# W1's gradient from the normalised input, multiplied with Wk at the end

**Profiler page.** One profiled execution on the slowest core, in us unless ns is written; L12 is line 12 of the kernel. 1 busy time (PEld: TensorE's weight loads), 2 busy tenths in 40 slices (PEclk: granted clock), 3 DMA queues, 4 the chain that ended last, 5 costly groups with the idle time before them and its releaser, 6 DMA issues.

```text
span 180.7 us, 3144 instructions
## 1 busy us (share of the span) xinstructions
PE 169.3 (94%) x1044; PEld 137.5 (76%) x1044; DVE 139.2 (77%) x544; ACT 96.5 (53%) x169; POOL 26.3 (15%) x37
## 2 busy tenths in 40 slices
PE   6888999998999999999999999999999999999960
PEld 6534466666557388889989999999999998999960
DVE  3899998998765889897485699676889775448692
ACT  3159776768554685447438336636336725436411
POOL 2460000000001444240000115000016000002011
PEclk9999999999999999999999999999999999999996
DMA  5992000000000000000000000100000100000100
GB/s 118 297 337 75 6 0 4 0 0 2 0 0 4 0 2 0 0 4 0 4 0 2 0 4 0 58 0 0 5 0 0 63 0 0 0 4 2 58 29 29
DMA packets 3567, 4.99 MB, mean 28 GB/s; under 512 B 352, under 2 KB 2016, under 8 KB 3552
## 3 DMA queue, kind: packets, MB, share of 16 engines
q1 hardware_dynamic: 3552, 4.81, 8.6%
HBM read 3.76 MB, written 1.05 MB: 27 GB/s over the span
## 4 chain that ended last, share of the span: by engine, by line
PE 77%; DVE 14%; issue 3%; ACT 1%; DMA 1%; POOL 1%; ACTq 0%; DVEq 0%; POOLq 0%
PE bank L383 72%; PE bank L391 4%; DVE stats L928 2%; DVE xn_tok L941 2%; DMA x_tok<-in_x_dram 1%; DVE mv L931 1%; POOL rstd L337 1%; PE bank L574 1%; DVE gate L1155 1%; DVE vpe L936 1%; DVE xnT L1074 1%; DVE alrT L1130 1%; PE bank L561 0%; DVE sig L1005 0%; DVE h1T L970 0%
## 5 line engine op out<-in xcount | busy, mean ns | idle before, releaser
L1208 DVE SCALAR_TENSOR_TENSOR xnT<-bank,w_tok,xnT 128x128 f32<-128x128 f32 x112 | 31.5, 345 | 21.5 <-PE bank L383 20.9
L337 POOL TENSOR_TENSOR rstd<-vpe,minus_half 128x4 f32<-128x4 f32 (+1 forms) x25 | 22.8, 919 | 150.6 <-DVE vpe L936 137.0
L383 PE MATMUL bank<-z_hi,fW_hi 128*128 128x512 f32 (+1 forms) x67 | 28.5, 428 | 0.2 <-ACT z_hi L723 0.2
L383 PE MATMUL bank<-z_hi,fW_lo 128*128 128x512 f32 (+1 forms) x67 | 25.3, 381 | 0.0
L383 PE MATMUL bank<-z_lo,fW_hi 128*128 128x512 f32 (+1 forms) x67 | 25.0, 385 | 0.0
L383 PEld LDWEIGHTS bank<-fW_sb,sig 128*128 128x128 f32 x192 | 23.1, 192 | 0.8
L383 PE MATMUL bank<-fW_sb,sig 128*128 128x128 f32 x192 | 23.4, 275 | 0.0
L862 ACT ACTIVATE sig<-bank,early_sb 128x512 f32<-128x512 f32 x24 | 15.9, 686 | 10.2 <-PE bank L383 10.2
L383 PEld LDWEIGHTS bank<-fW_sb,h1T 128*128 128x128 f32 x160 | 19.3, 192 | 1.1 <-issue 0.4
L383 PEld LDWEIGHTS bank<-fW_sb,k_tok 128*128 128x128 f32 x160 | 19.5, 191 | 0.8
L862 ACT ACTIVATE k_tok<-bank,early_sb 128x512 f32<-128x512 f32 x20 | 13.5, 687 | 11.6 <-PE bank L383 11.6
(11 more groups left out here) (143 smaller groups left out, 276.8 us busy)
## 6 DMA issues: line engine op xcount, KB each, us to landing
fW_raw<-in_fW_dram SPq DMA_DIRECT2D x1, 1024.0 KB, 9.4
x_tok<-in_x_dram SPq DMA_DIRECT2D x3, 256.0 KB, 4.6
out_dram<-xn_tok SPq DMA_DIRECT2D x3, 256.0 KB, 2.5
early_sb<-in_early_dram SPq DMA_DIRECT2D x1, 268.0 KB, 3.5
late_sb<-in_late_dram SPq DMA_DIRECT2D x1, 264.0 KB, 5.1
x_tok<-in_x_dram SPq DMA_DIRECT2D x2, 128.0 KB, 2.6
b_raw<-in_late_dram SPq DMA_DIRECT2D x16, 4.0 KB
out_dram<-xn_tok SPq DMA_DIRECT2D x2, 128.0 KB, 1.9
```

The lines of the kernel that those rows point to most:

```text
L337: pool.tensor_tensor(rstd[:, ln, where], vpe[:, ln, where], minus_half[:, 0:where.stop - where.start], ALU.pow).then_inc(rstd_ready[ln], 1)
L383: return pe.matmul(out_, lhsT, rhs, start=start, stop=stop)
L1208: last = dve.scalar_tensor_tensor(out=y_tok[:, t, :], in0=bank[Y_BANK[m % len(Y_BANK)]][:, i * P:(i + 1) * P], scalar=w_tok[:, t, e:e + 1] ...
```

**Timings so far.**

| | us |
|---|---|
| device time, median of 3 runs (182.44 to 183.13) | 182.47 |
| the profiled execution's own time, and its span | 182.53, 180.7 |
| TensorE busy (share of the span) | 169.3 (94%) |
| VectorE busy | 139.2 (77%) |
| ScalarE busy | 96.5 (53%) |
| mean granted TensorE clock, as a share of the full clock | 0.992 |
| ScalarE copy of one 128 x 128 block out of PSUM, mean | 0.278 |

**Reference program.**

```python
x_n  = layernorm(x)
keys = x_n @ Wk + bk
vals = x_n @ Wv + bv
alr  = 0.1 * sigmoid(x_n @ Wlr + blr)
def lmm(params, h):                   # two residual layers
    for W, b in params:
        h = h + silu(h @ W + b)
    return h
loss(params) = sum(alr * mean((lmm(params, keys) - vals) ** 2, axis=-1))
grads        = grad(loss)(((W1, b1), (W2, b2)))
new          = p * (1 - LR * WD) - LR * g / (sqrt(g * g) + EPS)   # for each p
retrieved    = lmm(new, x_n @ Wq + bq)
x1  = x + layernorm(retrieved)
out = x1 + layernorm(experts(layernorm(x1)))
```

**Change tried.** The normalised input is there token-major from the start. "gw1" now multiplies it with dz1, the step "k" is dropped, and two steps come behind the last "gw1": ScalarE copies the product to SBUF, and TensorE multiplies Wk with it and adds bk times b1's gradient as a product of one row. That row is made by a transpose ("row"), and bk comes as a row by a transfer of its own. The sum for the biases' gradients moves ahead of the wait for W2's gradient.

```diff
@@ -144,6 +144,9 @@
         mv = sb("mv", [P, 5, T, 2])
         vpe = sb("vpe", [P, 5, T])
         rstd = sb("rstd", [P, 5, T])
+        xw1 = sb("xw1", [P, P])
+        gb1_row, bk_row = sb("gb1_row", [1, P]), sb("bk_row", [1, P])
+        bk_row_in = sem("bk_row_in")
         neg_shift = sb("neg_shift", [P, T])
         neg_mean = sb("neg_mean", [P, T])
         minus_half = sb("minus_half", [P, TB])
@@ -182,6 +185,8 @@
         tr_mm, tr_out, q_mm, qT_ready, gw2_mm, gw1_mm, w2n_ready, w1n_ready, bn_ready = (
             sem(n) for n in ("tr_mm", "tr_out", "q_mm", "qT_ready", "gw2_mm", "gw1_mm",
                              "w2n_ready", "w1n_ready", "bn_ready"))
+        xw1_mm, xw1_ready, gbs_ready, gb1_mm, gb1_ready = (sem(n) for n in (
+            "xw1_mm", "xw1_ready", "gbs_ready", "gb1_mm", "gb1_ready"))
 
         rz1_mm, rs1_ready, rh1_done, rz2_mm, rs2_ready, r_done, r_tr = (sem(n) for n in (
             "rz1_mm", "rs1_ready", "rh1_done", "rz2_mm", "rs2_ready", "r_done", "r_tr"))
@@ -202,10 +207,10 @@
 
 
 
-        WAVE = ["dh1", "dz2", "z2", "h1", "n2", "z1", "alr", "gw2", "dz1", "v", "gw1", "k", "n1", "kp", "x", "fw"]
+        WAVE = ["dh1", "dz2", "z2", "h1", "n2", "z1", "alr", "gw2", "dz1", "v", "gw1", "n1", "kp", "x", "fw"]
 
         LAG = {"dh1": -1, "dz2": -1, "z2": 0, "h1": 0, "n2": 0, "z1": 1, "alr": 0, "gw2": -1, "dz1": -1,
-               "v": 1, "gw1": -1, "k": 0, "n1": 1, "kp": 2, "x": 3, "fw": 1}
+               "v": 1, "gw1": -1, "n1": 1, "kp": 2, "x": 3, "fw": 1}
 
         def wave(w):
 
@@ -213,7 +218,7 @@
             if w == NB:
                 last = NB - 1
                 yield from (("dh1", last), ("dz2", last), ("q", 0), ("gw2", last), ("dz1", last), ("q", 1),
-                            ("gw1", last), ("q", 2), ("q", 3))
+                            ("row", 0), ("gw1", last), ("wg1", 0), ("q", 2), ("q", 3))
                 return
             for what in WAVE:
                 b = w + LAG[what]
@@ -223,7 +228,7 @@
         TURNS = [("x", 1), ("x", 2)]
         FIRST_BANK = (7, 5)
         for w in range(NB + 1):
-            TURNS += [step for step in wave(w) if step[0] in ("x", "k", "h1", "dz2", "dz1")]
+            TURNS += [step for step in wave(w) if step[0] in ("x", "h1", "dz2", "dz1")]
 
 
         PARTS = [(TB * b, TB) for b in range(NB - 1)] + [(T - TB, TB // 2), (T - TB // 2, TB // 2)]
@@ -309,6 +314,9 @@
                          fW1.rearrange("e h f -> h e f")).then_inc(fw1_in, 16)
             sp.dma_start(fW2_sb[:].rearrange("p (e h) -> p e h", h=H),
                          fW2.rearrange("e (c f) h -> f (e c) h", f=P)).then_inc(fw2_in, 16)
+            bk_at = early_at["vectors"][0] + BK
+            sp.dma_start(bk_row[:], early[:, bk_at:bk_at + 1].rearrange("p o -> o p"),
+                         allow_slow_non_contiguous=True).then_inc(bk_row_in, 16)
             b2_first, b2_width = late_at["b2"]
             sp.wait_ge(b2_zeroed, 1)
             for first in range(0, P, E):
@@ -467,6 +475,18 @@
                     last = mm(into, left[:, t, :], right[:, t, :], start=(t == 0), stop=(t == T - 1))
                 if b == NB - 1:
                     last.then_inc(done, 1)
+
+            def bias_row():
+                pe.wait_ge(gbs_ready, 1)
+                pe.wait_ge(dh1_done, NB)
+                pe.transpose(bank[6][0:1, 0:P], gbs[:, 0:1], ident[:]).then_inc(gb1_mm, 1)
+
+            def w1_gradient():
+                pe.wait_ge(xw1_ready, 1)
+                pe.wait_ge(gb1_ready, 1)
+                pe.wait_ge(bk_row_in, 16)
+                mm(bank[3][:, 0:P], wk_sb, xw1[:], start=True, stop=False)
+                mm(bank[3][:, 0:P], bk_row[:], gb1_row[:], start=False, stop=True).then_inc(gw1_mm, 1)
 
             def keep_clock(scratch, count):
 
@@ -489,12 +509,12 @@
             steps = {
                 "dh1": dh1_product, "z2": z2_product, "v": v_product, "z1": z1_product,
                 "alr": alr_product, "kp": k_product, "q": q_product, "x": feature_major_x,
-                "k": lambda b: token_major("k", kT, b, kT_ready),
                 "h1": lambda b: token_major("h1", h1T, b, h1_done),
                 "dz2": lambda b: token_major("dz2", dz2T, b, dz2_done),
                 "dz1": lambda b: token_major("dz1", dz1T, b, dz1_done),
+                "row": lambda b: bias_row(), "wg1": lambda b: w1_gradient(),
                 "gw2": lambda b: gradient(bank[0][:, 0:P], h1_tok, dz2_tok, b, "dz2", gw2_mm),
-                "gw1": lambda b: gradient(bank[4][:, 0:P], k_tok, dz1_tok, b, "dz1", gw1_mm),
+                "gw1": lambda b: gradient(bank[4][:, 0:P], xn_tok, dz1_tok, b, "dz1", xw1_mm),
             }
             for w in range(NB + 1):
                 for what, b in wave(w):
@@ -768,6 +788,14 @@
                 act.wait_ge(q_mm, b + 1)
                 copy(cut(qT, b), bank[Q_BANK[b % len(Q_BANK)]][:], qT_ready, bias=col(BQ))
 
+            def bias_row_out():
+                act.wait_ge(gb1_mm, 1)
+                copy(gb1_row[:], bank[6][0:1, 0:P], gb1_ready)
+
+            def w1_gradient_out():
+                act.wait_ge(xw1_mm, 1)
+                copy(xw1[:], bank[4][:, 0:P], xw1_ready)
+
             def alr_out(b):
                 sigmoid(b, alr_mm, bank[1], alrT, blr_b, alr_ready)
 
@@ -788,8 +816,7 @@
             fw1_high(0)
             steps = {
                 "z2": sig2_out, "z1": sig1_out, "alr": alr_out, "kp": kT_out, "q": qT_out, "x": xnT_out,
-                "n1": nsig1_out, "n2": nsig2_out, "fw": fw1_high,
-                "k": lambda b: transposed("k", b, tok(k_tok, b)),
+                "row": lambda b: bias_row_out(), "wg1": lambda b: w1_gradient_out(), "n1": nsig1_out, "n2": nsig2_out, "fw": fw1_high,
                 "h1": lambda b: transposed("h1", b, tok(h1_tok, b)),
                 "dz2": lambda b: transposed("dz2", b, tok(dz2_tok, b)),
                 "dz1": lambda b: transposed("dz1", b, tok(dz1_tok, b)),
@@ -1059,14 +1086,15 @@
                     layer2(w)
             fw1_low(NB - 1)
             dve.wait_ge(late_in, 16)
+            dve.wait_ge(dz1_done, NB)
+            dve.tensor_reduce(gbs[:], gb[:], AX_X, ALU.add).then_inc(gbs_ready, 1)
+            dve.wait_ge(gbs_ready, 1)
             dve.wait_ge(gw2_mm, 1)
-            dve.wait_ge(dz1_done, NB)
-            run(link(dve.tensor_reduce(gbs[:], gb[:], AX_X, ALU.add)))
             second = adam(w2n[:], w2_sb, bank[0][:, 0:P], adam_tmp[:, 0, :], adam_tmp[:, 1, :], w2n_ready)
             biases = adam(bn[:], cols[:, B1:B1 + 2], gbs[:], gb_tmp[:], gb[:, 0, 0:2], bn_ready)
             run(second, biases)
             dve.wait_ge(gw1_mm, 1)
-            run(adam(w1n[:], w1_sb, bank[4][:, 0:P], adam_tmp[:, 2, :], adam_tmp[:, 3, :], w1n_ready))
+            run(adam(w1n[:], w1_sb, bank[3][:, 0:P], adam_tmp[:, 2, :], adam_tmp[:, 3, :], w1n_ready))
 
             def hidden_sum(p):
                 dve.wait_ge(rs1_ready, p + 1)
```

**Effect.** The kernel now needs 0.64% more time.

| kernel | median, us | ratio to the kernel before (95% interval) |
|---|---|---|
| before | 182.57 | |
| changed | 183.89 | 1.0064 (1.0048 to 1.0080) |

A forecast was written before the change was run, and what follows sets the result against it. VectorE, with TensorE close behind, was taken to bound the backward waves. Wave gain (0.6 us) and later W1 update (0.7 to 0.9 us) about cancel; Silu's table load tips it to 1.2 us more: 183.7 us, range 182.8 to 184.3.

The forecast's parts named there:

- The waves: Four backward waves: removing the key transposes gains time only where VectorE waits for the product behind them, about 0.6 us.
- The two steps named: Gains in the backward waves: 0.44 us in the wave at 30.42 us, an estimated 0.15 us in the last.
- The next wave: Backward wave with its product at 38.45 us: VectorE waited for nothing there, so no gain was counted.
- The new end: Behind the last wave: a copy and two matmuls make W1's update start 0.7 to 0.9 us later.
- the 0.75 scaled down from eight: Before W1's update: two matmuls with hand-over estimated at 0.75 us, from the 1.15 us of eight.
- gain and loss about cancel: Gain of about 0.6 us in the waves against W1's update starting 0.7 to 0.9 us later.
- The table load: Before the first Silu: the early instruction is lost, so the 1.28 us load moves behind the copies of the queries.
- Nothing given back behind it: From the first Silu the chain runs through TensorE with no slack, so no lost time is recovered.
- the dearer of its two cases: Silu's table load comes behind the waits before the first Silu and costs the full 1.28 us.
- the cheaper one: Silu's table load comes right behind ScalarE's last copy and costs about 0.6 us more than the later update.

**Why the prediction was right in its time and wrong in two terms.**

The main cause first: the change took the key transposes out of the waves, moved the sum of the biases' gradients ahead, and gained 1.0 us by both (181.75 us, ratio 0.9944, with the new end left out and Silu's table loaded early), but it lost more at one place, between the last wave and the first Silu of the retrieval. The longer way of W1's gradient costs 1.4 us (with the early load in both, ratio 1.0020 with the end in place, 0.9944 without it), and the table load of Silu, which the change sets loose without meaning to, costs 0.8 us (1.0064 without the early load, 1.0020 with it). Sum: -1.0 + 1.4 + 0.8 = 1.2 us, which is what was measured. By the traces the three are -1.01, +1.42 and +0.69 us, counted up to the first Silu from VectorE's first sum of layer one (h1T in the rows, which starts between 13.40 and 14.13 us in these executions). By the intervals of the ratios the gain is good to about 0.4 us, the new end to 0.5 us and the load to 0.4 us.

- **The waves: gain 0.6 us forecast, 1.0 us measured.** The two steps named were right: 0.44 us in the wave where VectorE waited for TensorE behind the transposes, and at the last wave 0.18 us against the 0.15 estimated (VectorE took up that wave's product 31.72 us after h1T instead of 32.45, 0.73 us earlier, of which 0.55 us were gained ahead of it). Three others were missed. The next wave gained 0.11 us, where the prediction counted nothing: the trace listed no wait, but the product stood 0.72 us behind the instruction ahead of it, and 0.61 us after the change. The transposes of the last dz2 used to stand behind the copy of the last keys out of bank 7 and no longer do, so the last product for W2's gradient comes another 0.1 us earlier. And the sum of the biases' gradients, which took VectorE 0.2 us between that product and W2's update, is through before the product ends; this part comes from the moved sum and not from the transposes, and no run tried it alone. The mechanism was right as far as it went, the term was too small by 0.4 us.
- **The new end: 0.7 to 0.9 us forecast, 1.4 us measured.** The forecast put a copy and two matmuls in the way of W1's update and took off the time that the update of W2 left free. Copy, two products and hand-overs took 1.30 us from the end of the product of x_n and dz1 (49.89 us) to W1's update (51.19 us). The copy was the 0.28 us of the forecast; the step that failed is the price of the two matmuls with their hand-over: 1.0 us and not the 0.75 scaled down from eight. The slack of 0.25 us that W2's update had left shrank to 0.1 us (with the new end left out, the product ended at 50.38 us and the update started at 50.46), because W2's update had moved forward by more. Another 0.16 us went behind the update (with the new end it starts 1.26 us later, the first Silu 1.42 us): in TensorE's order, a product with the new W2 (from 52.90 us), pushed back by the stall, kept the first product with the new W1 waiting until 53.76 us. The prediction had gain and loss about cancel; they didn't, and with the table loaded early the kernel was still 0.2% slower than before.
- **The table load: about 0.6 us forecast if it runs before the waits, 1.28 us if behind them; measured 0.7 to 0.8 us.** Dropping the last key step took the instruction with it that loads Silu's table early; that was right. The load ran before the waits: it began at 53.81 us, 0.02 us after ScalarE's last copy, and the product for the first Silu had begun only at 53.76 us. What stands open is the part of the load that the wait for that product doesn't cover. The 0.6 us had no working: 1.28 us less the wait of 0.84 us that the kernel before had gives 0.44 us, and a later update alone would lengthen the wait and hide more. But the last two products of the queries stand behind W1's gradient and the new end in TensorE's order, so ScalarE's last copy came later too, and the wait did not grow: with the table loaded early it was 0.60 us, and 1.28 less 0.60 us is what the load cost by the trace. In the kernel before, with only the early Silu taken out, it cost 0.6 us by the ratio (1.0032) and 0.47 us by the trace, since there the last copy of the queries ended earlier against the product.
- **Nothing given back behind it:** right. From the first Silu to VectorE's last step it took 124.02 us, and 124.04 us before.

The forecast of 183.7 us took gain and loss as equal, which leaves the whole 1.2 us to the load, near the dearer of its two cases, although the load came as in the cheaper one. In fact the new end lost 0.4 us more than the waves gained, and the load cost 0.8 us: the same sum from other terms. The gain was put 0.4 us too small and the new end 0.5 to 0.7 us too small, and what was left over of this was made up by a load priced 0.4 us too dear. That the time was met so closely is in part luck.

On the table load, the Trainium skill, "ScalarE: Activation LUTs", What ACT_TABLE_LOAD costs, gives 1283 ns for the load and a drain of about 1380 ns beside it, 2.66 us for a switch. The trace agrees with the first number (1283 ns) and shows nothing of the second: ScalarE's copy ended 0.02 us ahead of the load and the Silu started 0.01 us behind it. Here the switch cost 1.28 us, and the measurement decides.

**What to carry to other kernels.**

An instruction whose only use is to do something early (load a table, warm an engine) is often tied to a step of the schedule; when that step is dropped, look for what hung on it, and compare the table loads of the two traces first. Work taken out of a pipelined stage was worth here what the next waiting engine got back, but work put into the one chain between two stages, a copy, two small products and their hand-overs, counted nearly in full and delayed what stands behind it in the same engine's order. An end that comes once can so cost more than four waves save: 1.4 us against 1.0 us.

**What the runs showed of the hardware.**

At the new end, two products of 128 columns stand in a row, Wk's with full weights and bk's with weights of a single row. Of two passes each, they started 0.42 us apart and the next one 0.41 us after (50.25, 50.67 and 51.08 us), while the four products of a gradient with full weights, two passes each, follow one another at about 0.22 us (eight passes in 1.06 us, of which the last takes 0.28: 0.11 us a pass). So the product that contracts over one row was no cheaper than the full one ahead of it. What makes the spacing twice as long was not tried.

The transfer of bk as a row, 128 elements of 4 bytes, took its queue 8.0 us to issue and landed 11.3 us after the issue began, for 0.5 KB (7.1 and 10.6 us in the profile with the early Silu put back). It began at 5.54 us and is needed at 50.67 us, so the wait for it cost nothing here.
